# A state-space layer on one core: late gate tiles leave by ScalarE, and two reorderings at the batch change and in the tail

## What was changed

Three edits. The five gates of slots 6 and 7 leave by ScalarE, with SiLU in the same instruction, and the pass at the end of slot 7 covers only the three raw gates; in slot 6 the SiLU of x, B and C stands one weight split later. At slot 56 TensorE projects both tiles at the end of its slot. In the feed-forward part block 6 stands one slot later, and VectorE takes statistics of a slot ahead of its turning and additions.

```diff
-        FFN_NORM = [LAST + 1 + f for f in range(B * U - 1)] + [NSLOT + 1]
+        FFN_NORM = [LAST + 1 + f for f in range(B * U - 2)] + [NSLOT, NSLOT + 1]
...
 # TensorE
                         if IS_CONV[last]:
                             pe.wait_ge(taps, last_tap(step, c))
-                        elif c < ACT_GATES:
-                            pe.wait_ge(gate_raw, ACT_GATES * step + c + 1)
                         else:
-                            pe.wait_ge(gate_raw_v, (XT - ACT_GATES) * step + c - ACT_GATES + 1)
+                            pe.wait_ge(gate_up, XT * step + c + 1)
...
             def slot(sl):
                 feed_forward(sl, None, turn, multiply)
-                project(sl, sl.tiles()[:1])
+                input_late = sl.q0 == (G - 1) * SLOTS
+                if not input_late:
+                    project(sl, sl.tiles()[:1])
                 if sl.next:
                     prepare(sl.at(1))
-                project(sl, sl.tiles()[1:])
+                if not input_late:
+                    project(sl, sl.tiles()[1:])
...
+                if input_late:
+                    project(sl, sl.tiles())
...
 # ScalarE
-                    act.activation(gate[p][:, c], proj_ps[j % RING][:], ACT.Copy).then_inc(gate_raw, 1)
+                    act.activation(gate[p][:, c], proj_ps[j % RING][:],
+                                   ACT.Copy if c < RAW_GATES else ACT.Silu).then_inc(gate_up, 1)
...
             def silu_gate(sl):
                 p = 1 - sl.par
-                act.wait_ge(gate_raw, ACT_GATES * (sl.s + 2))
-                act.wait_ge(gate_raw_v, (XT - ACT_GATES) * (sl.s + 2))
-                act.activation(gate[p][:], gate[p][:], ACT.Silu).then_inc(gate_silu, 1)
+                v = gate[p][:, 0:RAW_GATES]
+                act.wait_ge(gate_up, XT * (sl.s + 1) + RAW_GATES)
+                act.activation(v, v, ACT.Silu).then_inc(gate_silu, 1)
...
                 for i in range(RING):
-                    if sl.k < X_SILU_SLOT:
-                        for j in now[max(i, early):i + 1]:
-                            leave_projection(sl, j)
+                    for j in now[max(i, early):i + 1]:
+                        leave_projection(sl, j)
                     split_w(sl.at(1), then[i:i + 1])
-                    if i == 0 and sl.proj and sl.k == X_SILU_SLOT:
+                    if i == 1 and sl.proj and sl.k == X_SILU_SLOT:
                         silu_x(sl)
...
 # VectorE
-            def leave_gate(sl, tiles):
...
                 dve.wait_ge(gate_silu, sl.s + 1)
+                dve.wait_ge(gate_up, XT * (sl.s + 1))
...
-                feed_forward(sl, token_stats, turn, add_ffn)
+                feed_forward(sl, token_stats, None, None)
+                feed_forward(sl, None, turn, add_ffn)
...
-                leave(sl, sl.tiles()[:1])
+                convolve(sl, conv[:1])
                 if sl.next:
                     times_scores(sl.at(1))
-                leave(sl, sl.tiles()[1:])
+                convolve(sl, conv[1:])
```

More of the change, by code:

```diff
@@ L44 @@
 X_SILU_SLOT = 6
-ACT_GATES = TILES[:FIRST_TILE[X_SILU_SLOT]].count("g")
+RAW_GATES = TILES[:FIRST_TILE[X_SILU_SLOT]].count("g")
 LAST_FREE = STEPS % 2
@@ L160, in build @@
         w_hi, w_lo, proj_mm = sem("w_hi"), sem("w_lo"), sem("proj_mm")
-        gate_raw_v = sem("gate_raw_v")
-        tap0, taps, gate_raw, x_silu, gate_silu = (sem("tap0"), sem("taps"), sem("gate_raw"),
+        tap0, taps, gate_up, x_silu, gate_silu = (sem("tap0"), sem("taps"), sem("gate_up"),
                                                    sem("x_silu"), sem("gate_silu"))
@@ L529, in turn @@
                 if f < 2:
-                    pe.wait_ge(gate_raw_v, (XT - ACT_GATES) * STEPS)
-                    pe.wait_ge(gate_raw, ACT_GATES * STEPS)
+                    pe.wait_ge(gate_up, XT * STEPS)
                     pe.wait_ge(taps, last_tap(STEPS - 1, CONV - 1))
@@ L1078, in slot @@
             def slot(sl):
-                leave = leave_gate if sl.k >= X_SILU_SLOT else convolve
+                conv = sl.tiles() if sl.k < X_SILU_SLOT else range(0)
                 if sl.next and leaves(sl.at(1)):
```

## The computation

```python
def _L0_attn_ref(h, in_proj_w, conv_w, conv_b, dt_bias, D, norm_w, out_proj_w):
    proj = h @ in_proj_w.T
    gate, xBC, dt = split(proj)                   # 8192, 8192 + 2 * 1024, 128
    xBC = silu(causal_conv4(xBC) + conv_b)
    x, Bm, Cm = split(xBC)
    y = ssd(x, Bm, Cm, D, dt, dt_bias)            # chunked scan
    yg = y * silu(gate)
    rstd = rsqrt(mean(yg ** 2 over the 1024 of a group) + 1e-5)
    return (yg * rstd) * norm_w @ out_proj_w.T

x = x + _L0_attn_ref(_layernorm(x), ...)
x = x + (_layernorm(x) @ sign) * softplus(scale)
```

## The kernel as it stood

| what | value |
|---|---|
| time, median of 3 runs | 1689.0 us |
| profiled execution: its own time / its span | 1690.6 us / 1688.8 us |
| TensorE busy | 1620.3 us, 96% |
| VectorE busy | 1399.2 us, 83% |
| ScalarE busy | 1165.6 us, 69% |
| GpSimd busy | 1027.3 us, 61% |
| mean granted TensorE clock | 0.990 |
| chain that ended last | PE 55%, ACT 17%, DVE 16%, issue 7% |

### Profiler output for the unedited kernel

How to read it: one execution, slowest core, us unless ns; L and a number is a source line. 1 busy time by engine, 2 the same in 40 slices (tenths; PEclk the granted TensorE clock), 3 DMA queues, 4 the chain that set the end, 5 groups by cost and what they waited for, 6 DMA issues and landing times.

```text
span 1688.8 us, 28719 instructions
## 1 busy us (share of the span) xinstructions
PE 1620.3 (96%) x9812; PEld 1287.1 (76%) x9812; DVE 1399.2 (83%) x2055; ACT 1165.6 (69%) x2255; POOL 1027.3 (61%) x1039
## 2 busy tenths in 40 slices
PE   5989999999999999999999999999999999999897
PEld 4767878777787877877787777878777787877676
DVE  5779697987969789795988969698896969889696
ACT  3586776767677676767667686766868676686751
POOL 2357566666756666664766657576665757666552
PEclk9999999999999999999999999999999999999999
DMA  3563233334224333424433333343333324333221
GB/s 117 149 168 102 93 121 122 119 107 134 91 100 126 121 120 107 131 91 146 132 103 125 101 118 116 100 135 103 115 111 112 122 92 142 103 113 107 84 92 37
DMA packets 104671, 191.09 MB, mean 113 GB/s; under 512 B 28496, under 2 KB 31696, under 8 KB 104016
## 3 DMA queue, kind: packets, MB, share of 16 engines
q1 hardware_dynamic: 104528, 189.26, 34.7%
HBM read 183.45 MB, written 5.77 MB: 112 GB/s over the span
## 4 chain that ended last, share of the span: by engine, by line
PE 55%; ACT 17%; DVE 16%; issue 7%; POOL 2%; DMA 1%; SPq 0%; DVEq 0%; ACTq 0%; POOLq 0%
PE proj_ps L393 28%; PE out_ps L393 13%; ACT seg L669 6%; DVE olo L1018 5%; PE y_ps L511 4%; PE y_ps L516 3%; PE st_ps L524 3%; ACT gate L642 2%; DVE seg L1061 2%; PE xT_ps L489 2%; ACT ysq L650 1%; ACT ohi L682 1%; ACT L660 1%; DVE xs L964 1%; ACT L642 1%
## 5 line engine op out<-in xcount | busy, mean ns | idle before, releaser
L745 POOL TENSOR_TENSOR wlo<-wraw,whi 128x512 fp32r<-128x512 f32 x288 | 367.1, 1293 | 259.7 <-ACT whi L594 259.7
L393 PE MATMUL proj_ps<-hThi,whi 128*128 128x512 f32 x1152 | 464.2, 403 | 12.1 <-POOL wlo L745 4.2
L393 PE MATMUL proj_ps<-hThi,wlo 128*128 128x512 f32 x1152 | 452.4, 393 | 0.0
L393 PE MATMUL proj_ps<-hTlo,whi 128*128 128x512 f32 x1152 | 450.6, 391 | 0.0
L669 ACT ACTIVATE seg<-seg,dtcs 128x128 f32<-128x128 f32 x1024 | 312.4, 388 | 92.3 <-POOL seg L777 92.3
L805 POOL TENSOR_TENSOR sq<-ysq 128x256 f32<-128x256 f32 x128 | 115.4, 902 | 331.8 <-ACT ysq L650 331.8
L964 DVE SCALAR_TENSOR_TENSOR xs<-proj_ps,par,xs 128x511 f32<-128x511 f32 (+2 forms) x384 | 286.1, 745 | 18.8 <-ACT xs L620 9.8
L393 PEld LDWEIGHTS proj_ps<-hThi,whi 128*128 128x128 f32 x1152 | 218.0, 189 | 56.9 <-POOL wlo L745 6.5
L393 PEld LDWEIGHTS proj_ps<-hThi,wlo 128*128 128x128 f32 x1152 | 217.4, 189 | 47.9
L393 PEld LDWEIGHTS proj_ps<-hTlo,whi 128*128 128x128 f32 x1152 | 218.3, 189 | 42.6 <-issue 0.2
L393 PE MATMUL out_ps<-ohi,yhi 128*128 128x512 f32 x512 | 227.2, 444 | 1.1 <-DVE ylo L1013 1.0
(11 more groups left out here) (149 smaller groups left out, 2744.5 us busy)
## 6 DMA issues: line engine op xcount, KB each, us to landing
wraw<-in_w SPq DMA_DIRECT2D x288, 256.0 KB, 3.0
csb<-cs_scratch SPq DMA_DIRECT2D x128, 512.0 KB, 4.1
oraw<-in_ow SPq DMA_DIRECT2D x128, 256.0 KB, 2.7
acc<-in_x SPq DMA_DIRECT2D x2, 1024.0 KB, 6.7
out<-acc SPq DMA_DIRECT2D x8, 256.0 KB, 2.0
hT_scratch<-ohi SPq DMA_DIRECT2D x1, 1024.0 KB, 4.9
hT_scratch<-olo SPq DMA_DIRECT2D x1, 1024.0 KB, 6.9
dtcs_scratch<-gate SPq DMA_DIRECT2D x16, 64.0 KB, 3.6
```

Of the source, the lines that this page charges most:

```text
L393: last = pe.matmul(out, a(kt), m(kt), start=start and kt == 0 and i == 0, stop=stop and kt == n_k - 1 and i == 2)
L745: pool.tensor_tensor(wlo[:, j % RING], wraw[:, j % RING], whi[:, j % RING].bitcast(F32), ALU.subtract).then_inc(w_lo, 1)
```

## Forecast, written ahead of the run

The prediction took TensorE, busy 96% of the span, to bound the steady part, with time won only where it waits. Its terms: 1689 - 17 - 2.5 - 1 + 1.5 = 1670 us, range 1663 to 1682.

## Measured

Run time stayed within half a per cent, down by 0.47%.

The changed kernel takes 1680.87 us (median of 5, 1680.69 to 1682.76) against 1688.99 us of the kernel before (median of 5, 1688.11 to 1691.27): ratio 0.9953, 95% interval 0.9938 to 0.9968. It is 8.1 us faster; 1670 us had been forecast, 19 us faster. The profiled execution spans 1681.0 us.

A forecast was written before the change was run, and what follows sets the result against it.

The forecast's parts named there:

- TensorE's recurring wait: Third slot of most steps: about 1.3 us for GpSimd's sum of squares, traced to ScalarE's backlog from the previous step's last slot.
- ScalarE is free 1.9 us earlier: Last slot of a step: shorter SiLU pass frees ScalarE about 1.9 us earlier; nearly all 14 waits go, about 17 us.
- A wait is worth the time that the profile shows: Third slot of a step: gain sized from the profile's waits, about 1.3 us each, 18.4 us in 14 waits.
- At the batch change preparing and scanning fill the 4.1 us wait: Batch change: preparing and scanning fill TensorE's 4.1 us wait for the reloaded input; about 2.5 us gained.
- a return of time: Batch change: the sum of squares and the late projection give back part of the filled wait, leaving about 2.5 us gained.
- The tail gains about 1 us: Tail: last block's statistics no longer behind block 6's addition, but block 6's product ahead of the last turn; about 1 us gained.
- At the start, weight splits behind a table load cost 1.5 us: Start of the kernel: weight splits that now stand behind a table load cost about 1.5 us.
- The rival: Each of 16 steps: weight splits reach GpSimd too late, TensorE waits 1 us more, old wait stays; 1705 us; slower 0.07.

## Looking back

### Why the change gained 8 us and not the 19 us of the forecast

**The main cause of the outcome.** The change gained 8 us and not 19 for two reasons. Of the time that the shorter SiLU pass freed on ScalarE at the end of each step, 1.66 us, a full 1.00 us became a new wait: ScalarE's next instruction writes the high part of y, whose one buffer TensorE's output projection still read. Only 0.66 us came through, and a step shortened by 98.81 - 98.13 = 0.68 us. The gates alone, with the other two edits taken back, gained 10.0 us where 17 had been forecast. And the new order at the batch change, which was to gain 2.5 us, cost 4.4 us by medians, about 3 us of it at equal clock. With useful work put into that 1.00 us wait and nothing else changed, the kernel took 1665.6 us instead of 1680.9 us, and TensorE's wait vanished from the ordinary steps; that shows the first. With the old order at the batch change alone put back it took 1676.5 us; that shows the second.

Step by step:

- *TensorE's recurring wait, in the third slot of a step, comes from a backlog of ScalarE that begins in the last slot of the step before.* Right, by the outcome. ScalarE's start moved by 0.66 us and the step by 0.68; with the backlog cut further the wait was gone. The way between is not one unbroken backlog: in the slots between, ScalarE waits 1.55 us for a load of `oraw` and 1.92 us for VectorE's `dend` (1.53 and 1.85 us before). So the delay passes through other engines too, and no run traced that link.
- *ScalarE is free 1.9 us earlier, which is more than 1.3 us, so nearly all 14 waits go and 17 us are gained.* This step failed. It looked at when ScalarE ended its pass, and not at what the next instruction waits for. The freed 1.66 us were near the estimate; the buffer behind them was overlooked, though the rows showed ScalarE waiting 3.86 us for the same output projection one slot earlier. The wait shrank from 1.28 to 0.60 us, and the gates alone gained 10.0 us.
- *A wait is worth the time that the profile shows, 1.28 us.* Too small. The run without the wait has steps of 97.26 us, so the old wait cost 98.81 - 97.26 = 1.55 us a step: neighbouring matmuls, which overlap in a dense stream, do not when TensorE stops between them. This would have raised the forecast; it did not cause the miss.
- *At the batch change preparing and scanning fill the 4.1 us wait: 2.5 us gained.* Wrong in sign. The wait for the input went, but three others came. TensorE's timeline of the changed kernel:

```profile
788.39 1.12 PE L521 MATMUL st_ps<-xdtd,btok 128*128 128x512 f32 x2 [1.59 <-POOL xdtd L795]
791.18 0.77 PE L473 MATMUL xT_ps<-const,sqs 128*128 128x128 f32 x2 [1.67 <-DVE xdt L1030]
...
803.63 0.50 PE L392 MATMUL proj_ps<-hThi,whi 128*128 128x512 f32 x1 [2.35 <-POOL wlo L746]
```

  They add up to 5.6 us. The scan came before GpSimd had its input `xdtd`, the transpose behind it came before VectorE was done with `xdt`, and the projection, put last, became late for ScalarE. ScalarE's timeline:

```profile
798.60 0.78 ACT L621 ACTIVATE xs<-proj_ps,par 128x512 f32<-128x512 f32 x1 [9.26 <-PE proj_ps L392]
799.27 2.44 ACT L671 ACTIVATE seg<-seg,dtcs 128x128 f32<-128x128 f32 x8
801.61 0.62 ACT L595 ACTIVATE whi<-wraw 128x512 fp32r<-128x512 f32 x1
```

  ScalarE stands 9.26 us at the first tile, and behind it in program order stand the decays and the weight split that the next slot needs. The prediction named a return of time but gave it 4.1 - 2.5 = 1.6 us. With the old order alone put back, the granted clock around the change was the same, 0.86. The stretch from the third slot of the step before the change to that of the step after it took 202.37 instead of 205.56 us, and TensorE's waits over 0.25 us in it added up to 4.5 instead of 6.9 us. That is 2.4 of the 3.2 us; three more stops, each costing some 0.27 us beyond its idle time (0.84 against 0.57 us), would make up the rest, by estimate. No run took the three waits apart.
- *The tail gains about 1 us.* The direction was right, the size too small: from the last of TensorE's recurring waits to the end, two traces without the new tail took 170.6 and 170.9 us, and two with it, otherwise alike or nearly so, 167.3 and 167.9 us; by medians the gain was 2.2 us. Statistics of the last block no longer stand behind an addition, as forecast. The surplus is partly the clock, which the last section shows.
- *At the start, weight splits behind a table load cost 1.5 us.* The cost came and was taken back. TensorE's wait there, until GpSimd had the low part of the weights, grew from 2.44 to 4.42 us; but a later wait for that low part, 2.72 us, went, and TensorE reached the first of the recurring waits at 128.39 us, against 128.50 us before. With both splits put back ahead of the gates these waits were 2.52 and 0.67 us and that point came at 124.63 us. Two other traces with the late splits have it at 126.6 and 127.5 us, so how much of these 3.8 us is the order stays open.
- *The rival: splits come too late for GpSimd, and TensorE waits 1 us more in each step.* They came 2.2 us later and did no harm in the steps: with both splits back ahead of the gates the kernel took 1679.0 us, the step stayed at 98.15 us and its wait at 0.61 us. The delay did push GpSimd's work beside VectorE's low part of y: this took 1.62 us, with GpSimd at work all the while, and with the splits back 0.72 us, with GpSimd at work in 0.25 us of it. The Trainium skill, page "SBUF — State Buffer", section "Who interferes with whom", says that a VectorE instruction with two inputs in SBUF contends with a GpSimd instruction that reads SBUF. The two times agree with it; here the loss lay off the path.

By terms: 17 us for the gates became 10, a gain of 2.5 at the batch change became a loss of 4.4, the tail's 1 became 2 to 3, and the loss of 1.5 at the start did not show in the time of that stretch. Two terms fell short by 7 us each, and two came out better by 1 to 2 us, so misses of both signs partly cancelled and 11 us are left.

### What to carry to other kernels

When work is taken off an engine, ask what its next instruction waits for: time freed ahead of a single buffer turns into a wait for that buffer's reader, and that part is worth nothing until other due work is put there. A stall is not removed by putting work into it that has inputs of its own still to come, or by delaying the piece that other engines stand behind in program order; check both sides of a swap. Size a short, recurring wait of TensorE by what the step takes without it, as the wait that the profile shows is too small.

### What the runs showed of the hardware

In these traces a short stop of TensorE cost more than its idle time. From the state product to the output projection, two products later, it took 1.10 us without a stop, 1.94 us with a wait shown as 0.57 us (0.84 us more) and 2.66 us with one shown as 1.29 us (1.56 us more).

Waits of nearly the same length met different clocks. In the tail of the changed kernel TensorE waited 3.00 us and then worked at the full granted clock, 2.4 GHz; windows of the changed kernel and then of the one before, the last 14 to 15 us:

```profile
core 0: us, PE busy (x) PEld busy (x) DVE busy (x) ACT busy (x) POOL busy (x), PEclk, DMA share, GB/s
1666.00:1681.00 15.00, 7.27 (x35) 5.45 (x34) 5.28 (x10) 1.19 (x2) 1.10 (x2) 1.00 0.09 35
```

```profile
1674.00:1688.00 14.00, 7.04 (x21) 4.76 (x19) 3.67 (x7) 0.60 (x1) 0.55 (x1) 0.76 0.10 37
```

In the kernel before, after waits of 3.06 us (at 1678.01 us) and 1.46 us (at 1680.38 us) with little work between them, the last product ran at the 1.2 GHz level: 5.2 us against 3.0 us. The new tail alone does not decide this: with it and the old order at the batch change, TensorE waited 3.01 us too, its clock then fell inside the product of block 6, and the mean in the last 15 us was 0.89. With the old tail it was 0.77; the difference is 1.8 us of full-speed time in 15 us, an estimate of the clock's part in the 3.3 us between these two tails. So part of the tail's gain goes with the clock. So does the spread at the batch change: with the same old order there, the stretch around it exceeded two ordinary steps by 2.6 us at a granted clock of 1.00, after a wait of 3.24 us, and by 6.1 us at 0.86, after a wait of 3.85 us.
